# Shorter groups of warm-up products ahead of the first head projections

## What was changed

Four entries of TensorE's list of steps get smaller numbers: the group behind the turning of the head weights goes from 36 products to 10, the one behind the turning of their peaks from 20 to 8, the 12 + 22 products ahead of the first projection become 12, and the 10 behind it become 4. That is 26 + 12 + 22 + 6 = 66 products fewer. Nothing else changes.

```diff
 PE_STEPS = """
-warm@0.27 xq@0.0 warm@0.2 conv@0.0 spread_bn@0.0 warm@0.4 turn_heads@0.0 warm@0.36 turn_head_peaks@0.0 warm@0.20
-xq@1.0 spread_heads@0.0 warm@0.12 xt1@0.0 conv@1.0 warm@0.12 warm@0.22 z@0.0 warm@0.10 z@0.1 z@0.2 z@0.3 max@0.0
+warm@0.27 xq@0.0 warm@0.2 conv@0.0 spread_bn@0.0 warm@0.4 turn_heads@0.0 warm@0.10 turn_head_peaks@0.0 warm@0.8
+xq@1.0 spread_heads@0.0 warm@0.12 xt1@0.0 conv@1.0 warm@0.12 z@0.0 warm@0.4 z@0.1 z@0.2 z@0.3 max@0.0
 max@0.1 warm@1.12 warm@1.6 turn_wo@0.0 max@0.2 warm@1.5 max@0.3 warm@1.14 max@0.4 warm@1.24 shift@0.0 warm@1.4 max@0.5
```

## What the kernel has to compute

```python
def reference(x, ...):
    # tok: convolution of signs over 3 taps, then batch norm
    xq, kq = ste_sign(x), ste_sign(kernel)
    h = (conv(xq, kq) + bias - moving_mean) * rsqrt(moving_var + 1e-3) + beta
    # 8 heads of softmax attention over layernorm(h)
    q = einsum('btd,hrd->bhtr', xn, Q)
    k = einsum('bud,hrd->bhur', xn, K)
    attn = softmax(einsum('bhtr,bhur->bhtu', q, k) / sqrt(d))
    h = h + einsum('bhtd,hde->bte', einsum('bhtu,bud->bhtd', attn, xn), VO)
    # then a mixture of 8 experts, a causal relu attention, a routed mixture of 6
    ...
    return h
```

## The kernel as it stood

| | |
|---|---|
| median of the timed executions | 265.26 us |
| the profiled execution, its own time | 265.3 us |
| the profiled execution, its span | 263.5 us (slowest core; the others 262.6 to 263.3 us) |
| TensorE matmuls, busy | 249.4 us, 95%, 1924 instructions |
| VectorE, busy | 213.5 us, 81% |
| ScalarE, busy | 160.8 us, 61% |
| GpSimd, busy | 133.8 us, 51% |
| warm-up products and turns of x (idb as weights, line 1512), count and busy | 188 products, 14.9 us |
| chain of waits by engine | PE 76%, DVE 12%, issue 4%, ACT 3%, POOL 2% |

### Profiler output for the unedited kernel

One profiled execution on the slowest core, in us unless ns is written; L12 is line 12 of the kernel. 1 busy time (PEld: TensorE's weight loads), 2 busy tenths in 40 slices (PEclk: granted clock), 3 DMA queues, 4 the chain that ended last, 5 costly groups with the idle time before them and its releaser, 6 DMA issues.

```text
span 263.5 us, 5575 instructions; the slowest of 8 cores (262.6 to 263.5 us)
## 1 busy us (share of the span) xinstructions
PE 249.4 (95%) x1924; PEld 120.1 (46%) x1924; DVE 213.5 (81%) x559; ACT 160.8 (61%) x235; POOL 133.8 (51%) x258
## 2 busy tenths in 40 slices
PE   6999899999999999999999999999999989788895
PEld 6877232222623432452343333643447555465654
DVE  5789888667889658899899878886858988998765
ACT  3053587866468957487999464769732683436360
POOL 6719304896661378184041553840148525846372
PEclk9999999999999999999999999999999999999999
DMA  4933600222200022220031040000000000000000
GB/s 129 243 103 98 145 0 5 63 61 62 62 3 0 6 58 61 60 62 2 3 79 44 11 112 2 3 0 3 2 3 1 0 2 0 20 2 21 2 19 20
DMA packets 12040, 10.37 MB, mean 39 GB/s; under 512 B 4398, under 2 KB 11246, under 8 KB 11886
## 3 DMA queue, kind: packets, MB, share of 16 engines
q1 hardware_dynamic: 11410, 9.71, 15.1%
q10 hardware_dynamic: 604, 0.33, 0.6%
HBM read 3.12 MB, written 0.52 MB: 14 GB/s over the span
## 4 chain that ended last, share of the span: by engine, by line
PE 76%; DVE 12%; issue 4%; ACT 3%; POOL 2%; DMA 1%; DVEq 0%; ACTq 0%
PE c_bank L1680 23%; PE g_bank L1487 18%; PE s_bank L1664 12%; PE m_bank L1487 11%; PE s_bank L1512 3%; PE s_bank L1487 2%; DVE shift L1269 2%; DMA bn_col<-bn_pack 1%; DVE y_tmp L1344 1%; PE c_bank L1512 1%; DVE o_tmp L1431 1%; PE g_bank L1758 1%; DVE shift_wide L1269 1%; ACT e_t L1032 1%; DVE part_sum L1297 1%
## 5 line engine op out<-in xcount | busy, mean ns | idle before, releaser
L957 ACT ACTIVATE probs<-s_bank,exp_scale 128x1024 f32<-128x1024 f32 x64 | 71.4, 1115 | 35.2 <-PE s_bank L1664 32.8
L1269 DVE TENSOR_REDUCE shift<-m_bank 128x2 f16<-128x1020 f32 x60 | 73.2, 1220 | 16.2 <-PE m_bank L1487 15.4
L1680 PE MATMUL c_bank<-probs,xn 128*64 128x512 f32 (+1 forms) x256 | 66.3, 613 | 0.0
L806 POOL TENSOR_TENSOR ln_r<-ln_var,minus_half 128x4 f32<-128x4 f32 x16 | 17.8, 1110 | 38.4 <-DVE ln_var L1204 38.3
L824 POOL TENSOR_TENSOR z_all<-z_whole,z_all 128x512 f16<-128x512 f32 x16 | 18.3, 1157 | 32.0 <-ACT z_whole L922 21.2
L1664 PE MATMUL s_bank<-q_both,k_twice 64*128 64x512 f16 x128 | 24.7, 382 | 0.6 <-ACT probs L957 0.6
L1680 PEld LDWEIGHTS c_bank<-probs,xn 128*64 128x64 f32 (+1 forms) x256 | 13.8, 135 | 24.4 <-issue 21.1
L1664 PE MATMUL s_bank<-q_shift,k_one 64*128 64x512 f16 x128 | 24.3, 376 | 0.0
L1487 PE MATMUL m_bank<-k_twice,q_both 64*128 64x510 f16 x112 | 21.7, 383 | 1.0 <-DVE shift L1269 1.0
L830 POOL TENSOR_TENSOR y_tmp<-y_tmp 128x256 f32<-128x256 f32 x14 | 10.2, 725 | 15.4 <-DVE y_tmp L1344 15.4
L830 POOL TENSOR_TENSOR vo_tmp<-vo_tmp 128x256 f32<-128x256 f32 x14 | 10.2, 726 | 12.3 <-DVE vo_tmp L1289 12.2
(11 more groups left out here) (382 smaller groups left out, 563.2 us busy)
## 6 DMA issues: line engine op xcount, KB each, us to landing
q_both<-z_all SPq DMA_DIRECT2D x16, 128.0 KB, 2.4
k_twice<-z_all SPq DMA_DIRECT2D x15, 128.0 KB, 2.4
wide<-wide_pack SPq DMA_DIRECT2D x1, 1164.0 KB
x_in<-x SPq DMA_DIRECT2D x4, 256.0 KB, 6.7
q_shift<-z_all SPq DMA_DIRECT2D x16, 64.0 KB, 2.1
k_one<-z_all SPq DMA_DIRECT2D x15, 64.0 KB, 2.0
w_raw<-lin_pack SPq DMA_DIRECT2D x1, 400.0 KB
out<-out_sb SPq DMA_DIRECT2D x3, 96.0 KB
```

The lines of the kernel that those rows point to most:

```text
L806: g.tensor_tensor(ln[which - 1]["r"][:], ln[which - 1]["var"][:], minus_half[:], ALU.pow).then_inc(factor_ready[which].sem, 1)
L957: a.activation(probs[m % PROBS][:], s_pair[:], ACT.Exp, scale=exp_scale[:, of:of + 1]).then_inc(probs_ready.sem, 1)
L1269: v.tensor_reduce(to, max_banks(b, m)[:, :, 0:T], axis=AX, op=ALU.max, negate=True).then_inc(max_ready.sem, 1)
L1680: last = t_.matmul(c_bank[s * D:(s + 1) * D, :], xn1[b % 2][0:keys, j, :], probs[q % PROBS][0:keys, s, :], start=j == 0, stop=j == NB - 1, ...
```

## Timing with the edit

About level: a run takes 0.41% more time than it did.

The changed kernel takes 266.43 us (median of 20 runs) against 265.31 us before; the ratio is 1.0041, with a 95% interval of 1.0027 to 1.0055. The kernel is slower by about 1.1 us, and it scatters more: the kernel before lies between 265.06 and 265.50 us in all but one of its runs, the changed one between 265.49 and 268.44 us. (Executions in which a whole die ran at a lower clock are left out of such ranges and of the ratios, not of the medians.)

A forecast was written before the change was run, and what follows sets the result against it. The prediction took the VectorE and GpSimd path to bound the front, with the stacked keys capping the scores. A gain of 0.35 us at the scores carried to the end: 265.26 - 0.35 = 264.9 us, range 264.2 to 266.1 us.

The forecast's parts named there:

- Little of the 3.7 us is on the path: Front of TensorE: the 66 removed products are worth 3.7 us, but VectorE and GpSimd set the path; maxima gain at most 0.48 us.
- The stacked keys do not move: Ahead of the real scores: keys are sent at 23.01 us after GpSimd subtractions on the unmoved VectorE chain, capping the scores.
- The gain of 0.35 us at the scores: At the real scores: 0.35 us taken as gained, carried through to the end because TensorE is full afterwards.
- counter-case: 10 to 17 us: a core at the lower clock doubles projections and first score products, 1.7 us in all, ending near 267.0 us.
- the hope that thinner activity is borne: Front, 12 to 14 us: core 1 had only 0.84 us of warm-up products and ended no later than core 5.

## Review

### Why the prediction was wrong

The forecast was 264.9 us, 0.35 us faster, in a range of 264.2 to 266.1 us; the kernel takes 266.4 us.

**The main cause of the outcome** is the shorter instruction stream of TensorE. With 66 products and their weight loads gone, a 16 KB packet of instructions that used to be read from 19 to 21 us, when the DMA engines were idle, is read from 24 to 27 us (the queue of instruction packets shows it), among the transfers that stack the first sequence's queries and keys. The transfer of keys that the first real scores wait for lands after 3.2 to 3.6 us, on one core 4.4 us, in place of 3.2 to 3.3, because one of its 16 parts is late. TensorE waits for it, and on four of eight cores the wait is followed by a stretch of about 3 us at the 1.2 GHz level, over the real scores and contexts, which costs 1.1 to 1.4 us. Two runs show from both sides that the length of the stream is the cause. The unchanged kernel with 27 products fewer in its stream, but the same columns of work, took 268.46 us. The changed kernel with its stream brought back to the old length, but the front as thin, took 265.47 us, a ratio of 1.0004 (0.9992 to 1.0015) to the kernel before.

**"Little of the 3.7 us is on the path" held.** VectorE sets the front. The 0.39 to 0.48 us that it idled ahead of the first maxima disappeared on the four cores that were at full clock from 15 to 18 us: there they start 7.0 us behind the end of the layer norm's first root on GpSimd (the root, from here on), before 7.3 to 7.8 us.

**"The stacked keys do not move" is the first step that failed.** Their issue did stay nearly where it was, 10.7 us behind the root (before 10.7 to 11.0). But only the issue was followed; the time from issue to landing was taken as given, 3.2 to 3.3 us, and it was the change itself that lengthened it to as much as 4.4 us, through a queue that the prediction had not looked at.

**The gain of 0.35 us at the scores is the second step that failed.** The prediction said that the keys cap the scores and took a gain all the same. Before, the scores already began 0.24 to 0.34 us behind the landing of the keys, the distance at which scores that wait for them begin (0.24 to 0.30 us), so there was 0.1 us at most to win there, and up to 0.3 us more on the two cores whose keys were issued latest. With the stream's length restored, they began 14.13 to 15.06 us behind the root, 14.20 in the median, against 14.14 to 14.55, 14.27 in the median, before: 0.07 us, and nothing in the time (265.47 against 265.32 us). In absolute times the scores of that run do start 0.47 us earlier in the median of its cores (25.87 against 26.34 us). But that is not the change: with the front left full and products taken out only behind the first maxima, the first maxima start 0.77 us earlier in the median too (18.76 against 19.53 us), since that profiled execution was ahead at the root already.

**The clock was seen as the danger, but its weight was put in the wrong place.** The counter-case named a core at the lower level between 10 and 17 us, for 1.7 us. The fall came, on six cores between 8 and 19 us, so the hope that thinner activity is borne, read from one core of before, was wrong. It costs little where it is short: three cores that fall at 13 to 17 us start their scores 14.35 to 14.54 us behind the root. Where it lasts from 12 to 18 us the maxima wait 1.3 to 1.4 us and the scores start 15.1 us behind the root, 0.8 us later than before; that core ends at 263.6 us only because its root came early, which is luck, and with the stream restored the one such core set the time. The fall that costs most is the one between 28 and 33 us, where TensorE is on the path. That it needs no thin front was shown by the unchanged kernel with 20 products taken out behind the first maxima: 266.33 us, cores with the fall at 263.9 to 264.5 us, cores without at 262.3 to 263.4 us.

**The rivals that fell.** That the thin front costs through its own clock: with the first two groups restored no core fell there, and the kernel took 269.14 us. That the late fall alone explains all: with the wait ahead of the scores filled by 16 products that kernel still took 267.10 us, and a core with a full clock ended at 264.1 us.

**What stays open.** That the packet belongs to TensorE's stream is inferred: it moved whenever that stream's length was changed ahead of it and came back with it. That the packet is what holds the one late part is inferred too: on three cores of the changed kernel, with landings late by 0.1 to 0.4 us, it is recorded only as the transfer ends. Later packets move as well; their cost was not separated, but the cores without a late fall end 236.7 to 237.7 us after their first scores in all these kernels, so it is at most 0.9 us. How the engine shares its time between such a packet and the others was not tried. The loss of 1.1 us was not split exactly between the later landing and the fall, as the fall follows from the wait. Not every wait brings it: waits of 0.3 to 0.4 us were followed by no late fall with the stream restored, waits of 0.3 to 0.5 us by a fall on four of eight cores where 20 products were missing behind the first maxima, and waits of 1.1 to 1.8 us on only three of eight with the first two groups put back.

### What to carry to other kernels

Instructions are cargo too. Before removing or adding some tens of instructions on a long stream, find the instruction packets in the DMA rows and ask where the next one will be read; if it lands among transfers that an engine waits for, the change pays there. And before a gain is carried past a point that waits for a transfer, take the distance from the landing to the first instruction behind it: here it was 0.24 to 0.34 us before the change, so next to nothing was to be gained there, though no row showed a wait. When warm-up products are cut, compare not the clock of the place they were cut from but the clock of the next place where TensorE is on the path, and do it on every core, since the slowest decides.

To test whether a change acts through its work or through its length, keep the one and change the other: the same columns in fewer or more products tell the two apart in one run each.

### What the runs showed of the hardware

- One 16 KB instruction packet took 1.4% of 16 engines over 4 us (0.9 us of one engine) at a quiet time on core 6, and up to 5.2% over 2 us (1.7 us) among other transfers. With 27 products fewer in the stream, or with the first two groups put back, the transfer in flight then landed 0.6 to 1.5 us late: k_twice after 3.9 to 4.8 us in place of 3.3, or k_one after 3.5 in place of 2.3.
- A late landing comes from one or two of the 16 parts: with 27 products fewer in the stream, core 0's fifteenth part came at 25.97 us and the last at 27.48 us; before, the two lay 0.01 to 0.02 us apart on every core.
- An issue on another queue takes longer meanwhile: SyncE's first issue of k_twice took 1.46 to 2.13 us on the eight cores of the kernel with the first two groups put back, against 0.76 to 0.86 us before.
- 27 products and weight loads fewer moved the packet by 2 to 5 us, from 19.4 to 21.0 us to 22.8 to 25.2 us.
- With the same busy time of TensorE from 24 to 28 us (2.49 and 2.48 us), one core fell to a granted clock of 0.50 and another stayed at 1.00.
